# Expert down-projection in rows of tokens: two float32r parts, and the last 32 rows of four experts in four column groups

### What is the reference?

```python
buf = jnp.zeros((NUM_EXPERTS, CAPACITY, H), x.dtype).at[se, rank].set(x[st], mode='drop')
h = jnp.einsum('ech,efh->ecf', buf, expert_w1)
x1, x2 = jnp.split(h, 2, axis=-1)
out = jnp.einsum('ecf,ehf->ech', x1 * jax.nn.silu(x2), expert_w2)
y = out[se, jnp.clip(rank, 0, CAPACITY - 1)]
y = jnp.where(valid[:, None], y * sw[:, None].astype(y.dtype), 0.0)
combined = jnp.zeros((T, H), x.dtype).at[st].add(y)
return (shared_out + combined).reshape(B, S, H)
```

### Which lines change?

`down` is turned round: the hidden values are now the stationary tiles (128 tokens), the down weights are the moving operand (256 features), so the result comes out in rows of tokens and needs neither the copy `zt` nor `turn_back`. It uses `split_matmul`: three float32r matmuls for each of the six blocks. For that ScalarE rounds the down weights (`round_weights`) and the hidden values (`round_hidden`), and VectorE subtracts to get the rest (`rest_of_weights`, `rest_of_hidden`).

The last 32 rows of an expert stay fp32 and are kept in `gr`. Once in four experts `rests` multiplies those of four experts, each in its own 32 columns of the array (`tile_position`) and its own 32 partitions of the result. The last four experts are done in three calls (two, one, one). VectorE scales all four at once (`scale_rests`). So the scatters of an expert come five experts after it instead of two, and `za` has eight places.

The down weights get eight places (four in `wring`, four in the new `w2x`), because `rests` reads them up to four experts later. The load of an expert is three parts: two halves of the up weights once `up(e - 4, 1)` is done, and the down weights, which from expert 8 on wait for the set of four that read their place. SP's loop is written out for eight. VectorE's loop is now written out for all 64 experts.

In `attn1` the buffers `vb` and `pv` move into `wring`; in `program` the lists and gather buffers are allocated earlier and `sw_hi`, `sw_lo` are freed before `experts`.

```diff
             def load(e, i, s):
-                sp.wait_ge(down_ready, e - RING + 1)
+                sp.wait_ge(up_ready, 2 * (e - RING) + 2)
                 apart(sp)
-                for c in range(PARTS):
-                    if 1 <= c <= 2:
-                        sp.wait_ge(up_ready, 2 * (e - RING + 2) + c)
-                        apart(sp)
-                    n = slice(c * WCOLS // PARTS, (c + 1) * WCOLS // PARTS)
-                    sp.dma_start(g.wring[:, s, n], a["experts"][ds(e, 1), :, n].rearrange("o p n -> p (o n)")
-                                 ).then_inc(g.w_loaded[s], 16)
+                for c in range(2):
+                    n = slice(c * W1 // 2, (c + 1) * W1 // 2)
+                    sp.dma_start(g.wring[:, r, n], a["experts"][ds(e, 1), :, n].rearrange("o p n -> p (o n)")
+                                 ).then_inc(g.w_loaded[r], 16)
+                if not known(e, TURNS):
+                    sp.wait_ge(rest_ready, 2 * i + s // RING - 1)
+                    apart(sp)
+                sp.dma_start(w2_at[s], a["experts"][ds(e, 1), :, W1:WCOLS].rearrange("o p n -> p (o n)")
+                             ).then_inc(g.w_loaded[r], 16)
...
+            def add(e, i, s, groups=None):
...
                 pool.wait_ge(z_ready, e + 1)
                 apart(pool)
+                pool.wait_ge(zq_ready, q + 1 if groups is None else groups)
+                apart(pool)
...
             def hidden(e, i, s, h):
...
+                dve.tensor_tensor(gt[:, s % 2, f, :], up[:, :, 0:P], sil[:, h, :, 0:P], ALU.mult)
+                dve.tensor_tensor(gr[:, s, f, :], up[:, :, P:CAP], sil[:, h, :, P:CAP], ALU.mult).then_inc(gt_ready, 1)
+
+            def rest_of_hidden(e, s, h):
+                dve.wait_ge(hi_ready, 3 * e + h + 2)
+                f = slice(h * HF, (h + 1) * HF)
+                dve.tensor_tensor(gt_lo[:, s % 2, f, :], gt[:, s % 2, f, :], gt_hi[:, s % 2, f, :].bitcast(F32), ALU.subtract
+                                  ).then_inc(lo_ready, 1)
+
+            def rest_of_weights(e, s):
+                dve.wait_ge(hi_ready, 3 * e + 1)
+                dve.tensor_tensor(w2_lo[:, s % 2, :, :], w2[s], w2_hi[:, s % 2, :, :].bitcast(F32), ALU.subtract
+                                  ).then_inc(lo_ready, 1)
...
             def body(e, i, s):
+                keep_weights(e, i, s)
+                hidden(e, i, s, 0)
+                if not known(e, 1):
+                    rest_of_hidden(e - 1, (s - 1) % TURNS, 1)
+                if not known(e, 2):
+                    scale(e - 2, (s - 2) % TURNS)
+                rest_of_weights(e, s)
+                rest_of_hidden(e, s, 0)
+                if s % RING == 1 and not known(e, RING):
+                    q = 2 * i + s // RING - 1
+                    scale_rests(q, (s // RING - 1) % 2, q)
...
+                hidden(e, i, s, 1)
...
+            def round_weights(e, i, s):
+                act.wait_ge(g.w_loaded[s % RING], 16 * PARTS + 48 * (2 * i + s // RING))
+                if not known(e, 2):
+                    act.wait_ge(down_ready, e - 1)
+                act.activation(w2_hi[:, s % 2, :, :], w2[s], ACT.Copy).then_inc(hi_ready, 1)
...
             def body(e, i, s):
+                if not known(e, 1):
+                    round_hidden(e - 1, (s - 1) % TURNS, 1)
+                round_weights(e, i, s)
                 silu(e, 0)
                 if not (isinstance(e, int) and e == E1 - 1):
-                    keep_xt(e + 1, (s + 1) % (2 * RING))
+                    keep_xt(e + 1, (s + 1) % TURNS)
+                round_hidden(e, s, 0)
                 silu(e, 1)
-                if not (isinstance(e, int) and e == 0):
-                    keep_zt(e - 1, (s - 1) % RING)
...
             def down(e, s):
-                pe.wait_ge(gt_ready, 2 * e + 2)
-                if not (isinstance(e, int) and e == 0):
-                    pe.wait_ge(zt_ready, e)
-                for d in range(2):
-                    for f in range(KF):
-                        ins = pe.matmul(ps[:, DOWN, d * CAP:(d + 1) * CAP], w2[s][:, f, d * P:(d + 1) * P],
-                                        gt[:, s % 2, f, :], start=(f == 0), stop=(f == KF - 1))
+                pe.wait_ge(lo_ready, 3 * e + 3)
+                if not known(e, 2):
+                    pe.wait_ge(z_ready, e - 1)
+                for f in range(KF):
+                    ins = split_matmul(pe, ps[:, DOWN[s % 2], 0:D], (gt_hi[:, s % 2, f, :], gt_lo[:, s % 2, f, :]),
+                                       (w2_hi[:, s % 2, f, :], w2_lo[:, s % 2, f, :]), f == 0, f == KF - 1)
                 ins.then_inc(down_ready, 1)
-            def turn_back(e, s):
...
+            def rests(count, s, last, first=0, upto=RING):
+                if not known(count, 1):
+                    pe.wait_ge(zq_ready, count)
+                pe.wait_ge(gt_ready, 2 * last + 2)
+                for f in range(KF):
+                    for j in range(first, upto):
+                        ins = pe.matmul(ps[CAPX * j:CAPX * (j + 1), REST, 0:D], gr[:, s + j, f, :], w2[s + j][:, f, :],
+                                        start=(f == 0), stop=(f == KF - 1), tile_position=(0, CAPX * j))
+                ins.then_inc(rest_ready, 1)
...
             def body(e, i, s):
...
+                if not known(e, 1):
+                    down(e - 1, (s - 1) % TURNS)
+                if s % RING == 0 and not known(e, RING):
+                    rests(2 * i + s // RING - 1, (s - RING) % TURNS, e - 1)
+                if isinstance(e, int) and e == E1 - 2:
+                    rests(E1 // RING - 1, RING, E1 - 3, 0, 2)
+                if isinstance(e, int) and e == E1 - 1:
+                    rests(E1 // RING, RING, E1 - 2, 2, 3)
```

More of the change, by code:

```diff
@@ L1977, in load @@
             def load(e, i, s):
-                if isinstance(e, int) and e < RING:
+                r = s % RING
+                if known(e, RING):
                     if e == 2:
@@ L1997, in gather @@
             def gather(e, s, q):
-                if not (isinstance(e, int) and e < RING):
+                if not known(e, RING):
                     pool.wait_ge(turned, e - RING + 1)
@@ L2047, in body @@
                     gather(e + AHEAD, (s + AHEAD) % RING, 2 * i + (s + AHEAD) // RING)
[L2048 to L2053, removed]
+                if known(e, RING + 1):
+                    return
+                if isinstance(e, int) and e > LAST:
+                    late = e - LAST - 1
+                    for n in (LAST - RING + 2 * late, LAST - RING + 2 * late + 1):
+                        add(n, n // TURNS, n % TURNS, None if n < LAST else E1 // RING)
+                else:
+                    add(e - RING - 1, i - (s < RING + 1), (s - RING - 1) % TURNS)
+            steps(pool, E1, body, TURNS)
+            add(E1 - 2, E1 // TURNS - 1, TURNS - 2, E1 // RING + 1)
+            add(E1 - 1, E1 // TURNS - 1, TURNS - 1, E1 // RING + 2)
             pool.wait_ge(added, 32 * E1)
@@ L2057, in _, with keep_weights @@
         def _(dve):
[L2058 to L2062, removed]
+            def keep_weights(e, i, s):
+                r, p = s % RING, s // RING
+                dve.wait_ge(gathered[r], 16 * (2 * i + p + 1))
+                if r == 0:
+                    dve.wait_ge(rest_gathered[p], 16 * (i + 1))
+                    if not known(e, TURNS):
+                        dve.wait_ge(zq_ready, 2 * i + p - 1)
+                if not known(e, RING):
@@ L2085, in body @@
-            def body(e, i, s):
-                keep_weights(e, 2 * i + s // RING, s % RING, i, s // RING)
-                hidden(e, s, 0)
-                if not (isinstance(e, int) and e < 2):
-                    scale(e - 2, (s - 2) % RING)
-                hidden(e, s, 1)
-            steps(dve, E1, body, 2 * RING)
-            scale(E1 - 2, (E1 - 2) % RING)
-            scale(E1 - 1, (E1 - 1) % RING)
+                if not known(e, TURNS):
+                    dve.wait_ge(added, 32 * (e - TURNS + 1))
@@ new lines, in scale, with scale_rests @@
+                dve.tensor_scalar(za[:, s, :], ps[:, DOWN[s % 2], 0:D], wa[:, s % RING:s % RING + 1], None, ALU.mult
+                                  ).then_inc(z_ready, 1)
+            def scale_rests(q, p, count, first=0, upto=RING):
+                dve.wait_ge(rest_ready, count + 1)
+                dve.wait_ge(weights_kept, RING * q + upto)
+                if not known(q, 2):
+                    dve.wait_ge(added, 32 * RING * (q - 1))
+                n = slice(CAPX * first, CAPX * upto)
+                dve.tensor_scalar(zq[n, p, :], ps[n, REST, 0:D], wq[n, p:p + 1], None, ALU.mult).then_inc(zq_ready, 1)
@@ L2096, in _ @@
+            for e in range(E1):
+                body(e, e // TURNS, e % TURNS)
+            rest_of_hidden(E1 - 1, TURNS - 1, 1)
+            scale(E1 - 2, TURNS - 2)
+            scale_rests(E1 // RING - 1, 1, E1 // RING, 2, 3)
+            scale(E1 - 1, TURNS - 1)
```

(17 more changed lines are left out.)

165 lines of the change are left out of this document (84 added, 81 removed).

### Where does the old version spend its time?

The page is one execution under the profiler, slowest core; times in us unless marked ns, Lnnn a source line. Parts: engine busy times, 40 slices in busy tenths (PEclk is TensorE's granted clock), DMA queues, the critical chain, the costliest instruction groups (busy, mean ns, idle before and its releaser), DMA issues. The chain is left out here.

```text
span 1396.4 us, 27742 instructions
## 1 busy us (share of the span) xinstructions
PE 1257.5 (90%) x9549; PEld 1115.4 (80%) x9550; DVE 616.1 (44%) x1485; ACT 418.8 (30%) x801; POOL 484.2 (35%) x698
## 2 busy tenths in 40 slices
PE   1878869999799985999779999999999999999995
PEld 1444436777677754999779999999999999999995
DVE  4676656775466675989512122122122122122121
ACT  1455652111333423767311121121121121121120
POOL 4234202221101141333225445444444444444433
PEclk9998987999999987999889999999999999999998
DMA  7411100001756534011147888887887887888871
GB/s 206 177 41 26 37 20 20 0 0 52 185 145 149 117 77 147 27 35 45 29 146 246 265 268 247 272 267 244 265 265 248 269 268 247 262 266 250 270 231 19
DMA packets 101567, 221.70 MB, mean 159 GB/s; under 512 B 16258, under 2 KB 65402, under 8 KB 101115
## 3 DMA queue, kind: packets, MB, share of 16 engines
q1 hardware_dynamic: 77626, 192.01, 43.0%
q0 software_dynamic: 19712, 24.79, 8.7%
q10 hardware_dynamic: 4160, 4.00, 1.0%
HBM read 197.75 MB, written 24.12 MB: 159 GB/s over the span
## 5 line engine op out<-in xcount | busy, mean ns | idle before, releaser
L2163 PE MATMUL ps<-xt,wring 128*128 128x160 f32 x3072 | 440.5, 300 | 0.7 <-ACT xt L2105 0.7
L2163 PEld LDWEIGHTS ps<-xt,wring 128*128 128x128 f32 x3072 | 424.8, 191 | 1.2 <-ACT xt L2105 1.1
L2072 DVE TENSOR_TENSOR gt<-ps,sil 128x480 f32<-128x480 f32 x128 | 84.2, 658 | 523.1 <-ACT sil L2112 523.1
L2173 PE MATMUL ps<-gt,wring 128*128 128x160 f32 x1536 | 219.1, 299 | 0.0
L2173 PEld LDWEIGHTS ps<-gt,wring 128*128 128x128 f32 x1536 | 212.1, 190 | 0.0
L2037 POOL DMA_INDIRECT out<-za,to_a x64 | 102.3, 1598 | 290.2 <-DVE zb L2083 288.2
L2112 ACT ACTIVATE sil<-ps 128x480 f32<-128x480 f32 x128 | 73.1, 571 | 366.2 <-PE ps L2163 366.2
L408 DVE TENSOR_REDUCE qpad<-ps 128x2 f32<-128x512 f32 x128 | 83.1, 688 | 45.0 <-PE ps L561 43.8
L2039 POOL DMA_INDIRECT out<-zb,to_b x64 | 85.3, 1333 | 19.5 <-issue 19.5
L2007 POOL DMA_INDIRECT xa<-table,rows_a x61 | 62.8, 1030 | 52.3 <-POOL rows_a L2004 36.2
L485 ACT ACTIVATE pt<-ps,bm 128x1024 f32<-128x1024 f32 x64 | 67.8, 1111 | 43.3 <-PE ps L575 43.3
(11 more groups left out here) (253 smaller groups left out, 2062.3 us busy)
## 6 DMA issues: line engine op xcount, KB each, us to landing
wring<-in_experts SPq DMA_DIRECT2D x256, 576.0 KB, 4.5
ks<-k_dram SPq DMA_DIRECT2D x24, 256.0 KB
qs<-q_dram SPq DMA_DIRECT2D x24, 256.0 KB
k_dram<-kparts SPq DMA_DIRECT2D x8, 512.0 KB, 2.9
q_dram<-qparts SPq DMA_DIRECT2D x8, 512.0 KB, 3.3
ctx_t<-in_ctx_t ACTq DMA_DIRECT2D x6, 512.0 KB, 3.9
wring<-in_shared SPq DMA_DIRECT2D x1, 2304.0 KB
x_state<-in_x SPq DMA_DIRECT2D x1, 2048.0 KB, 9.3
```

Of the source, the lines that this page charges most:

```text
L2072: dve.tensor_tensor(gt[:, s % 2, h * HF:(h + 1) * HF, :], ps[:, UP + 2 * h + 1, 0:HF * CAP].rearrange("p (f c) -> p f c", c=CAP), sil[:, h ...
L2163: ins = pe.matmul(ps[:, UP + 2 * h + n, f * CAP:(f + 1) * CAP], w1[s][:, d, c:c + P], xt[:, x, d, :], start=(d == 0), stop=(d == 1))
L2173: ins = pe.matmul(ps[:, DOWN, d * CAP:(d + 1) * CAP], w2[s][:, f, d * P:(d + 1) * P], gt[:, s % 2, f, :], start=(f == 0), stop=(f == KF - 1))
```

### How fast was the old version?

| | us |
|---|---|
| median of 3 runs | 1398.19 |
| lowest and highest run | 1393.49, 1398.35 |
| profiled execution, its own time | 1398.17 |
| span of its instructions | 1396.4 |

### What was expected?

TensorE bounds the expert stage; the average step falls from 10.49 to 9.69 us. From the first down-projection at 723.27, steps, sets and eight last scatters end the span at 1356.5; with 1.8 us around it 1358.3, forecast 1359, range 1347 to 1382.

### Did it help?

The kernel now needs 2.3% less time.

The changed kernel takes 1364.85 us (median; 1363.45 to 1369.44), the kernel before, run beside it, 1397.38: ratio 0.977, 95% interval 0.975 to 0.980. Run again beside the other experiments, the unaltered changed kernel took 1361.19 beside 1399.28: 0.971, interval 0.968 to 0.974. The forecast was 1359, its range 1347 to 1382: the direction and the mechanism are right, the size is 6 us short on the first occasion and 2 on the second. The two intervals don't touch: an interval covers the runs of one occasion and no more.

What follows compares the result with a forecast made beforehand.

Steps and rivals of the forecast that it cites:

- The bound and the step: Expert stage: TensorE's issued work sets the step, 10.49 us before, 9.69 on average after (8.93 without a set, 11.97 with).
- The down-projection: TensorE, each expert: eighteen float32r matmuls at 0.1188 us, 2.14 us, replace 3.26 us plus 0.43 of transposes back.
- The set of four: TensorE, once in four experts: 48 instructions in four overlapping column groups, 3.03 us with entry and exit, 0.76 an expert.
- the rival built on it: Last 32 rows: column groups take turns, a set costs 10.8 us, 7.7 more, total 1475 us; chance 4%.
- What hides the rest: Expert step: added VectorE and ScalarE work stays hidden behind TensorE, with 1.3 us and 0.9 us of cover.
- The rival in which VectorE waits for GpSimd: Expert step: VectorE's subtraction waits for a whole 1.6 us scatter, TensorE loses 18 us, total 1377; chance 12%.
- The loads: Expert stage: weight loads stay hidden, DMA engines busy at a share of 0.91, asking for 288 GB/s.
- GpSimd: Expert stage: gathers and scatters are 6.8 us of work in a 9.69 us step, hidden until the end.
- weights late: Expert stage: DMA engines sustain only a 0.84 share, step stays near 10.49 us, total 1398 to 1406; chance 5%.
- scatters bind: GpSimd: a landing over 6.5 us binds the step; of 7.5 us makes it 10.7, total about 1420; chance 3%.
- The end: Last eight scatters run 5.49 us apart, the eighth at 1345.4 us, and the span ends at 1356.5.
- The sum: Whole kernel: first down-projection at 723.27 as before, then steps, sets and last scatters; 1358.3 us, forecast 1359.

Runs made afterwards that it cites:

- the late subtraction: Changed kernel with VectorE's second subtraction for the hidden values moved behind the scaling and the weights' subtraction: 1404.23 us, ratio 1.004.
- the busier GpSimd: Changed kernel with GpSimd filling an unread tile twice for each expert, ahead of its waits: 1490.21 us in one run.
- the buffer moves alone: Kernel before with only the moves of buffers and the new order of allocation: 1401.31 us, ratio 1.0007.
- the earliest trace: Profile of the changed kernel with two extra GpSimd fills for each expert; first down-projection at 723.07 us; the run took 1490.21 us.

### Why was the prediction right, point by point?

*The bound and the step.* Right: TensorE sets the step before and after, at 2.4 GHz in both, and the step is the sum of what it issues. 8.89 us without a set, where the working gives 8.88 without the share of the last rows' transposes; four experts with their set take 38.7 us (1001.16 to 1039.86 in the same trace), 9.68 a step where the sum has 9.69.

*The down-projection.* Right to 0.1 us. Eighteen starts stand 0.119 us apart, as in the earlier trace rows. The passage into float32r, bounded by 0 and 0.27 us, is 0.11 us wide (1010.04 to 1010.27 instead of 0.12), but the first start comes 0.1 us early, so that next to nothing is left: the end taken was the right one.

*The set of four.* 2.73 us, 0.10 in the up half behind it and 0.09 in entering it, 2.92 against 3.03 forecast. Line 1366 in the earlier trace rows was the right neighbour. The rule of the Trainium skill that the prediction set against it ("TensorE: Matmul & The Clock Gate", Part 3, a weight load overlaps a matmul in flight only if its row group differs) doesn't hold here: 48 instructions with a load each, all on the same rows, take 2.80 us, as long as twelve. But the rival built on it was a real danger of another kind, since the order of two loops decides whether the groups overlap.

*What hides the rest.* VectorE's subtraction ended at 1008.74 and the down-projection started at 1010.04: 1.3 us of cover, as forecast, and the late subtraction showed that it is no more. ScalarE has more than the 0.9 us forecast: it waits 1.61 us for TensorE ahead of silu in the same step.

```profile
1008.19 0.55 DVE L2113 TENSOR_TENSOR gt_lo<-gt,gt_hi 128x384 fp32r<-128x384 f32 x1
...
1006.95 0.57 ACT L2180 ACTIVATE sil<-ps 128x480 f32<-128x480 f32 x1 [1.61 <-PE ps L2240]
```

The durations are those worked out from the earlier trace rows: 1.75 and 0.55 us on VectorE, 1.48 and 0.52 on ScalarE. The rival in which VectorE waits for GpSimd fell, and in an unforeseen way. A subtraction of the weights and a copy on GpSimd, begun within 0.02 us of each other:

```profile
1009.05 1.75 DVE L2119 TENSOR_TENSOR w_lo<-w2x,w_hi 128x1536 fp32r<-128x1536 f32 x1
...
1009.07 1.77 POOL L2046 COPY to_a<-list_a 128x1 uint32 x1
```

The copy's median is 0.20 us; here it lasts as long as the subtraction. It is no single case: in this trace 14 of the 64 copies of that line begin at most 0.04 us into a subtraction of the weights, and all 14 last 1.75 to 1.78 us. All 64 subtractions of the weights take 1.74 to 1.78 us, and all 128 of the hidden values, which the rival was about, 0.55 to 0.56, so VectorE never waits as long as a scatter (1.6 us). How it would fare beside scatters was hardly tried: two of these 192 begin inside one, and are no longer than the others; 30 begin inside a gather, and aren't either. The Trainium skill ("SBUF — State Buffer", "Who interferes with whom") says of this exclusion that issue order decides who blocks. The trace agrees: GpSimd's copy, begun second, is the one that lasts longer, and GpSimd has room for it.

*The loads.* Right: a share of 0.85 and 278 GB/s, forecast 0.91 and 288, and no wait of TensorE for a load. The rival "weights late" fell.

*GpSimd.* Hidden, as forecast, but its step was mis-sized. Its waits, beside the earlier trace rows:

```profile
POOL out L2057 <- DVE zq L2138: 92.1, 15, 19.0
POOL out L2057 <- DMA out<-zq,to_b: 88.6, 33, 4.3
```

It now waits as much for landings as for VectorE. The work alone is 7.5 us a step, not 6.8, by the busier GpSimd. By the rows of the changed kernel a plain step is 6.6 us of work, but the sum left out the gather of the last rows, which adds 2.0 us once in four experts, and about as often a copy that lasts as long as VectorE's subtraction adds 2.0 more. And the wait for a landing, which the sum took from the end of the kernel, where no load runs (2.3 us behind the end of the instruction), is longer in the middle: 5.2 us (1014.22 + 1.32 to 1020.71). The landing (median, us) and scatters in the order of time:

```profile
out<-zq,to_b POOLq DMA_INDIRECT x64, 5.3
```

```profile
1012.32 1.59 POOL L2057 DMA_INDIRECT out<-za,to_a  x1 [1.02 <-issue]
1014.22 1.32 POOL L2060 DMA_INDIRECT out<-zq,to_b  x1 [0.30 <-issue]
...
1020.71 1.59 POOL L2057 DMA_INDIRECT out<-za,to_a  x1 [2.79 <-DMA out<-zq,to_b]
...
1029.73 1.59 POOL L2057 DMA_INDIRECT out<-za,to_a  x1 [3.40 <-DMA out<-zq,to_b]
...
1042.42 1.62 POOL L2057 DMA_INDIRECT out<-za,to_a  x1 [5.08 <-DVE zq L2138]
```

A scatter follows the one before after 8.4 to 9.0 us, and once in four experts GpSimd waits 5 us for the set. So some 5 of the 38.7 us of four experts are left, where the forecast's 2.9 a step made 11.6: the rival "scatters bind" was nearer than its 3% made it look.

*The end.* Right to 0.5 us from the first down-projection on: scatters 5.6 us apart (5.49 in the earlier trace rows) and TensorE done 22 us before the end. What was late next, had the scatters come earlier, was VectorE's scaling of the last pairs.

*The sum.* The step that failed is the silent one: that the stages ahead take what they took in the one profile of before. They took 7.0 us more in the first profile after. The moves account for at most some 4 us, by the buffer moves alone, and by the earliest trace perhaps for none; the rest goes with the granted clock there. The profile of before was an early one: of the nine others only one begins its first down-projection earlier than 723.27. The forecast's range had room for the costs of the change, and none of its own for this wander of 11 us between executions; it held the time because the other terms were right.

### What carries over to other kernels?

A change that makes one engine's step a sum of known forms can be priced to a per cent from rows of the same form elsewhere in the same trace; then ask of every helping engine not how busy it is but how long before its due time its last instruction ends, for 0.55 us moved to the wrong place took back all 38. Small matmuls in column groups should be interleaved, group after group in the inner loop. For a stage compare from its own first instruction, since stages ahead can wander by more than the term in question.

### What was unexpected in the hardware?

Four column groups of 12 instructions, interleaved, take 2.80 us; two take 2.78 and one 2.78. The same four in turn take 8.05. Three float32r matmuls of 256 columns take 0.36 us where the two instructions of one fp32 matmul take 0.43. A GpSimd copy of one column begun 0.02 us into a VectorE subtraction of two SBUF tiles lasts 1.77 us instead of 0.20, as long as the subtraction. A scatter of 32 rows lands 5.3 us after its issue while weights are loaded, and the next scatter starts 5.2 us after the end of its instruction on GpSimd, 2.3 us when no weights are loaded.
